# Two-layer block on one core: products of split fp32 operands become products of unsplit fp32 operands, and the down product is turned round

## The chip, the cores and the metric

One core of a Trainium2 chip runs the whole program. The metric is the time of one execution on the device, in microseconds.

## The reference, cut to what matters

Two layers act on x of shape (2, 512, 256). In each, a normalised copy of x passes an attention-like branch s and a gating branch g, and x becomes x + s * silu(g). All inputs are float32.

```python
x = L0_attn_hidden_states
xn = _layernorm(x, axis=-1)
s = _L0_attn_ref(xn, ...)
g = _silu(_L0_ffn_ref(xn, ...))
x = x + s * g
xn = _layernorm(x, axis=-1)
s = _L1_attn_ref(xn, ...)
g = _silu(_L1_ffn_ref(xn, ...))
x = x + s * g
```

Layer 0's attention has 16 heads of 16 with rotary embedding. For each query it keeps its own block of 32 keys and the best others, four in all, by the product with the mean key of a block; then come a causal softmax, the weighted values, a root-mean-square normalisation for each head and the output projection. Layer 0's gating branch is a mixture of experts: a router picks 2 of 8 experts of width 176, a shared expert has width 352, and each computes

```python
g = silu(einsum('td,edh->teh', x, w_gate)) * einsum('td,edh->teh', x, w_up)
routed = einsum('teh,ehd,te->td', g, w_down, comb)
shared = silu(x @ sw_gate) * (x @ sw_up) @ sw_down
```

Layer 1's attention branch is a gelu branch times a convolved branch that runs through a gated linear recurrence over the 512 tokens of each batch; its gating branch picks one of 8 edits for each token and applies it.

## The kernel before

Everything is written out by hand for the five engines and tied by semaphores. TensorE computes in products with a 128x128 stationary operand and up to 512 moving columns. To multiply float32 operands, the kernel splits an operand into a high part of type fp32r and the remainder of the same type, and `split_matmul` (lines 147 to 151) adds three products: high by high (line 149), high by low (line 150) and low by high (line 151). ScalarE makes a high part by a copy with a cast, and GpSimd or VectorE subtracts it from the original for the remainder.

Layer 0 starts with the normalisation on VectorE (line 586), TensorE's transposes (852), the high part of xT on ScalarE (461), the remainder on VectorE (591), and the split of the projection weights on ScalarE and GpSimd (457, 382). `project` (857) gives queries and keys (512 columns) and values with router logits (264 columns) for eight tiles of 128 tokens. VectorE rotates them (602 to 606), GpSimd adds (409).

Then the loop over STEPS = 28 steps begins, two halves of 512 tokens by CH = 14 chunks of 128 hidden units (11 of routed experts, 3 of the shared one). A step s is on TensorE `gate_product` (988) into bank 3, `up_product` (1000) into bank 4 with the spread of the experts' weights into bank 5 (1013), and, one step late, `down` of step s - 1 in two halves (1016). ScalarE takes the tanh of bank 3 (537), VectorE forms s2 (798) and uv (807 or 810) and the result gb (812 or 814), or GpSimd does the last product (422) in steps 5 to 15 of routed experts. gb is split too: gh on ScalarE (555), from step 16 = DVE_STEP on VectorE (819), and gl on GpSimd (426). The chunk's weights come in with one load of 384 KB (452) into two buffers `wr`, and are split into `wh` (474, from step 16 on 794) and `wl` (388), three buffers each. In `down` a tile of gh or gl with 128 tokens is stationary and the 256 columns of the down weights move, so the result y has tokens on partitions: a half is two tiles of three products.

Between these products stand SLOTS = 4 slots a step, in which the attention runs in an order given by constants at lines 86 to 101. Slots 0 to 3 and 12 to 15 transpose the rotated queries and keys of batch 0 and 1 (880), cut them into three bf16 parts (ScalarE 505, 509, 513, VectorE 617, GpSimd 404) and SP writes these to DRAM and reads them back as stacked operands QS and KS (330, 343, 346). Slots 6 and 18 compute the block gates (890), slots 6 to 11 and 20 to 30 the selection on VectorE (646, 649, 652), slots 14 and 34 the transposes of the selection's bias (900), which ScalarE copies (480) and SP sends through DRAM into QS (319, 322). From slot 20 to 63 `scores_by_query` (918) gives score units to VectorE, which takes their maxima (687). From slot 64 on `scores_by_key` (937) gives units to ScalarE's exp (530), `values_sum` (963) multiplies them with V, and after each group of four heads VectorE copies (707, 713) and normalises the output: sums (728 to 733), the inverse root on GpSimd (393), the scaling (738, 739).

After the loop the output is transposed (1075), split (568 on ScalarE, 836 on VectorE) and multiplied with the split output weights (1085); VectorE copies y (774), ScalarE takes its tanh (492), VectorE forms silu (780) and the product with the output (841), and GpSimd adds x (444). A block of its own holds layer 1: its normalisation (1307 to 1317), transposes (1478), split (1219, 1210, 1223, 1323) and a copy xT (1326), the two input products `branch_in` (1481), a small product for the edits (1530, 1534, 1540), convolution (1357, 1359), the gates' products of unsplit fp32 operands at line 1510, the recurrence (1420 to 1430) and the output product at line 1522, unsplit as well.

## Time and profile before

| | |
|---|---|
| three runs | 424.27, 424.85 and 425.32 us, median 424.85 |
| profiled execution, first to last instruction (span) | 422.4 us |
| median less that span | 2.4 us |
| TensorE products, busy | 348.9 us (83%), 2028 records |
| TensorE weight loads, busy | 240.3 us (57%) |
| VectorE, busy | 300.3 us (71%) |
| ScalarE, busy | 170.7 us (40%) |
| GpSimd, busy | 172.9 us (41%) |
| mean granted TensorE clock | 0.935 |
| read from HBM, written | 24.99 MB, 4.82 MB |

The profiled execution is known by its span; its own time as the three runs count it is not given, and the 2.4 us stand for what lies around it. The times are in microseconds unless marked ns. PE is TensorE, PEld its weight loads, DVE is VectorE, ACT is ScalarE, POOL is GpSimd, SP is SyncE. The end of a product is modelled, so products that follow each other overlap in the record, and the distance of their starts tells more than their lengths. A product of unsplit fp32 operands appears as two records, one of fp32r or bf16 operands as one. PEclk is the granted clock as a share of 2.4 GHz.

### The profile page before, as it was taken

The page shows a single profiled execution, that of the slowest core. Times are in us where ns is not written, and L with a number is a line of the kernel's source. Part 1 is how long each engine was busy: PE and PEld are TensorE (multiplying, and loading weights), DVE is VectorE, ACT ScalarE, POOL GpSimd, SP SyncE. Part 2 cuts the span into 40 slices and gives each one's busy share as a digit, 9 for nine tenths or more (in the row PEclk, how much of TensorE's full clock was granted, in tenths as well). Part 3 has the DMA queues.
Part 4 walks back from the last instruction along what each step waited for, and adds up shares of the span by engine and source line. Part 5 has one row for each costly group of instructions (what it writes and reads, how often), then busy time and mean ns, then how long its engine had stood idle before and what let it go on. Part 6 is the DMA issues. An engine that isn't in the chain of part 4 may idle for free. (4 is left out here: it accounts for less than half of the span.)

```text
span 422.4 us, 6057 instructions
## 1 busy us (share of the span) xinstructions
PE 348.9 (83%) x2028; PEld 240.3 (57%) x2028; DVE 300.3 (71%) x857; ACT 170.7 (40%) x305; POOL 172.9 (41%) x119
## 2 busy tenths in 40 slices
PE   0697767668779989999999999999682888996881
PEld 0586555546546657676665665656581776444641
DVE  3867489867997877894444764684668859758794
ACT  1422453551224323226444445544212475956610
POOL 5654283473444642554256526664536000000023
PEclk9999689697999999999999999999966789999898
DMA  8300168987793311212211141110006100000011
GB/s 267 74 23 21 50 160 178 163 141 182 183 180 88 87 47 44 70 37 52 63 43 42 40 137 39 39 37 2 1 2 216 48 0 2 0 1 0 2 50 50
DMA packets 17009, 30.20 MB, mean 71 GB/s; under 512 B 3140, under 2 KB 12012, under 8 KB 16556
## 3 DMA queue, kind: packets, MB, share of 16 engines
q1 hardware_dynamic: 12946, 18.80, 19.2%
q10 hardware_dynamic: 4032, 11.01, 9.0%
q8 instruction: 16, 0.26, 0.3%
q14 instruction: 15, 0.12, 0.1%
HBM read 24.99 MB, written 4.82 MB: 71 GB/s over the span
## 5 line engine op out<-in xcount | busy, mean ns | idle before, releaser
L388 POOL TENSOR_TENSOR wl<-wr,wh 128x768 fp32r<-128x768 f32 x28 | 51.2, 1829 | 65.3 <-ACT wh L474 49.1
L530 ACT ACTIVATE PT<-bank 128x512 f32<-128x512 f32 (+1 forms) x88 | 44.3, 557 | 39.5 <-PE bank L952 39.4
L687 DVE TENSOR_REDUCE mx<-bank 128x1 f32<-128x384 f32 (+3 forms) x88 | 52.2, 635 | 7.2 <-PE bank L934 6.9
L149 PE MATMUL bank<-xh,wh 128*128 128x512 f32 x112 | 50.7, 452 | 4.0 <-DVE gb L812 1.4
L426 POOL TENSOR_TENSOR gl<-gb,gh 128x512 fp32r<-128x512 f32 x28 | 36.5, 1302 | 37.5 <-DVE gh L819 24.9
L151 PE MATMUL bank<-xh,wl 128*128 128x512 f32 x112 | 45.7, 408 | 0.0
L150 PE MATMUL bank<-xl,wh 128*128 128x512 f32 x112 | 45.5, 407 | 0.0
L933 PE MATMUL bank<-KS,QS 112*128 112x128 bf16 (+3 forms) x128 | 32.9, 310 | 12.5 <-DVE mx L687 6.8
L1213 POOL TENSOR_TENSOR left<-xn,x 128x256 f32<-128x256 f32 x8 | 7.0, 898 | 85.1 <-DVE xn L1440 85.1
L149 PE MATMUL bank<-wh,gh 128*128 128x256 f32 x112 | 36.9, 329 | 0.5 <-POOL gl L426 0.5
L537 ACT ACTIVATE th<-bank 128x512 f32<-128x512 f32 x28 | 16.7, 597 | 45.9 <-PE bank L151 45.8
L798 DVE SCALAR_TENSOR_TENSOR s<-th,bank 128x512 f32<-128x512 f32 x28 | 19.1, 683 | 21.3 <-ACT th L537 21.3
L1510 PE MATMUL lbank<-u,w_ai 128*128 128x512 f32 x72 | 31.3, 593 | 1.9 <-issue 1.9
L150 PE MATMUL bank<-wl,gh 128*128 128x256 f32 x112 | 32.0, 286 | 0.0
L149 PEld LDWEIGHTS bank<-xh,wh 128*128 128x128 f32 x112 | 22.2, 198 | 17.2 <-issue 8.4
L151 PE MATMUL bank<-wh,gl 128*128 128x256 f32 x112 | 31.9, 285 | 0.0
L393 POOL TENSOR_TENSOR small<-small,mhalf 128x16 f32<-128x16 f32 x8 | 25.0, 3119 | 15.1 <-DVE small L733 15.1
L951 PE MATMUL bank<-QS,KS 115*128 115x512 bf16 (+3 forms) x128 | 30.3, 303 | 0.0
L933 PEld LDWEIGHTS bank<-KS,QS 112*128 112x128 bf16 x128 | 12.6, 99 | 28.4 <-DVE mx L687 17.4
L149 PEld LDWEIGHTS bank<-wh,gh 128*128 128x128 f32 x112 | 21.8, 194 | 9.9 <-issue 6.2
L934 PE MATMUL bank<-tri,ident_b 128*128 128x128 bf16 x128 | 25.0, 225 | 0.0
L151 PEld LDWEIGHTS bank<-xh,wl 128*128 128x128 f32 x112 | 21.9, 196 | 5.3
(233 smaller groups left out, 824.7 us busy)
## 6 DMA issues: line engine op xcount, KB each, us to landing
wr<-in_w_chunks_dram ACTq DMA_DIRECT2D x28, 384.0 KB, 3.1
KS<-parts_dram SPq DMA_DIRECT2D x12, 256.0 KB, 8.0
parts_dram<-wp SPq DMA_DIRECT2D x12, 128.0 KB
QS<-parts_dram SPq DMA_DIRECT2D x2, 768.0 KB
parts_dram<-x SPq DMA_DIRECT2D x12, 128.0 KB
w_ai<-in_w_ai_dram SPq DMA_DIRECT2D x1, 1152.0 KB, 6.6
x<-in_x_dram SPq DMA_DIRECT2D x2, 512.0 KB, 6.6
QS<-parts_dram SPq DMA_DIRECT2D x2, 512.0 KB
```

Of the source, the lines that this page charges most:

```text
L149: pe.matmul(out, l_hi, r_hi, start=start, stop=False, skip_group_check=skip)
L150: pe.matmul(out, l_hi, r_lo, start=False, stop=False, skip_group_check=skip)
L151: return pe.matmul(out, l_lo, r_hi, start=False, stop=stop, skip_group_check=skip)
L388: pool.tensor_tensor(wl[:, s % 3, :, :], wr[:, s % 2, :, :], wh[:, s % 3, :, :].bitcast(F32), ALU.subtract).then_inc(wl_ready, 1)
L393: pool.tensor_tensor(small[:, 2, :, :], small[:, 1, :, :], mhalf[:, 0:TB * HG].rearrange("p (i h) -> p i h", h=HG), ALU.pow).then_inc(rms_ ...
L426: pool.tensor_tensor(gl[:, s % 2, :], gb[:, :], gh[:, s % 2, :].bitcast(F32), ALU.subtract).then_inc(gl_ready, 1)
L530: act.activation(PT[:, k % 8, 0:n], bank[k % 2][:, 0:n], ACT.Exp, scale=float(DH) ** -0.5).then_inc(P_ready, 1)
L687: dve.tensor_reduce(mx[:, b * TB + i, heads[0]:heads[-1] + 1], bank[k % 2][:, 0:len(heads) * n].rearrange("p (h n) -> p h n", n=n), AX.X, ...
L933: pe.matmul(out, QS[0:R_MAX, b, h, i * P:(i + 1) * P], KS[0:R_MAX, b, h, 0:n], start=True, stop=False)
L934: ins = pe.matmul(out[:, n - P:n], ident_b[:, :], tri[:, 0, :], start=False, stop=True)
L951: pe.matmul(out, KS[0:R_ALL, b, h, j * P:(j + 1) * P], QS[0:R_ALL, b, h, j * P:S], start=True, stop=False)
L1510: ins = pe.matmul(bank[3 * g + p][:, :], w_ai[:, k, w], u[:, b, k, :], start=(k == 0), stop=(k == HT - 1))
```

## The change

Every product of split operands becomes one product of the unsplit float32 operands, and what made the parts is gone: the casts on ScalarE and VectorE and the subtractions on GpSimd and VectorE, with their buffers and semaphores. The chunks' weights have four buffers, and TensorE reads them where the load put them. gb has two buffers. In `down` the weights' tile of 128 columns is stationary and gb with its 512 tokens moves, so that a half is one product and the result has the 256 model columns on partitions. VectorE therefore copies it to yT, and at the end TensorE transposes silu's factor (16 transposes), which ScalarE copies to y. The banks of the output's transposes and of the output product are others. The test `pool_weighs` is written with B_SLOT // SLOTS, which is the 16 that DVE_STEP was. In layer 1 xT is made by ScalarE and VectorE, two tiles each, and `w_lr` has memory of its own.

```diff
@@ layer 0, ScalarE
             def load_chunk(s):
-                if s >= 2:
-                    act.wait_ge(wh_ready, s - 1)
-                    act.wait_ge(wl_ready, s - 1)
-                act.dma_start(wr[:, s % 2, :, :], a["w_chunks"][s % CH]).then_inc(w_in[s % 2], 16)
+                if s >= WBUF:
+                    act.wait_ge(down_done, s - WBUF + 1)
+                act.dma_start(wr[:, s % WBUF, :, :], a["w_chunks"][s % CH]).then_inc(w_in[s % WBUF], 16)
...
+            def gate_rows(n):
+
+                for k in range(2):
+                    act.wait_ge(yTT_ready, 2 * n + k + 1)
+                    act.copy(y[:, n * TB + 2 * k:n * TB + 2 * k + 2, :],
+                             bank[Y_BANKS[n][k]][:, :].rearrange("p (t d) -> p t d", d=D)).then_inc(y_ready, 1)
...
                 if s >= 1:
                     act.wait_ge(G_read, s)
+                    act.wait_ge(g_ready, s)
                 act.activation(th[:, :], bank[3][:, :], ACT.Tanh, scale=0.5).then_inc(th_ready, 1)
...
-                if s < DVE_STEP:
-                    split_chunk(s + 1)
...
-                if s < DVE_STEP:
-                    act.wait_ge(g_ready, s + 1)
-                    if s >= 2:
-                        act.wait_ge(down_done, s - 1)
-                    act.copy(gh[:, s % 2, :], gb[:, :]).then_inc(gh_ready, 1)
@@ layer 0, GpSimd
-                pool.wait_ge(gh_ready, s + 1)
-                if s >= 2:
-                    pool.wait_ge(down_done, s - 1)
-                pool.tensor_tensor(gl[:, s % 2, :], gb[:, :], gh[:, s % 2, :].bitcast(F32),
-                                   ALU.subtract).then_inc(gl_ready, 1)
@@ layer 0, VectorE
-                if s >= DVE_STEP and s + 1 < STEPS:
-                    dve.wait_ge(w_in[(s + 1) % 2], 16 * ((s + 1) // 2 + 1))
-                    dve.wait_ge(wl_ready, s + 1)
-                    dve.wait_ge(down_done, s - 1)
-                    dve.tensor_copy(wh[:, (s + 1) % 3, :, :], wr[:, (s + 1) % 2, :, :]).then_inc(wh_ready, 1)
...
-                if s >= DVE_STEP:
-                    dve.wait_ge(g_ready, s + 1)
-                    dve.wait_ge(down_done, s - 1)
-                    dve.tensor_copy(gh[:, s % 2, :], gb[:, :]).then_inc(gh_ready, 1)
@@ layer 0, TensorE
-                pe.wait_ge(wl_ready, s + 1)
+                pe.wait_ge(w_in[w], 16 * (s // WBUF + 1))
...
-                    ins = split_matmul(pe, bank[3][:, :], wh[:, w, k, 0:P], wl[:, w, k, 0:P],
-                                       xh[:, k, part], xl[:, k, part], k == 0, k == KD - 1)
+                    ins = pe.matmul(bank[3][:, :], wr[:, w, k, 0:P], xT[:, k, part], start=(k == 0), stop=(k == KD - 1))
...
-                pe.wait_ge(gl_ready, s + 1)
+                pe.wait_ge(g_ready, s + 1)
                 if c == 0 and s:
                     pe.wait_ge(y_read, 2)
-                for o in range(2):
-                    ins = split_matmul(pe, bank[6 + k][:, o * D:(o + 1) * D],
-                                       gh[:, s % 2, tokens(2 * k + o)], gl[:, s % 2, tokens(2 * k + o)],
-                                       wh[:, w, 2, :], wl[:, w, 2, :], c == 0 and o == 0, c == CH - 1, skip=True)
+                ins = pe.matmul(bank[6 + k][:, :], wr[:, s % WBUF, 2, tokens(k)], gb[:, s % 2, :],
+                                start=(c == 0), stop=(c == CH - 1))
...
+            def transpose_gate(n):
+
+                pe.wait_ge(yT_ready, n + 1)
+                if n == 0:
+                    pe.wait_ge(y_read, 2 * HALVES)
+                for k in range(2):
+                    for i in (2 * k, 2 * k + 1):
+                        for c in range(KD):
+                            ins = pe.transpose(bank[Y_BANKS[n][k]][:, (i % 2 * KD + c) * P:(i % 2 * KD + c + 1) * P],
+                                               yT[:, n, c, tokens(i)], ident[:, :])
+                    ins.then_inc(yTT_ready, 1)
...
+            transpose_gate(0)
             for n in range(2 * B):
...
-                ins.then_inc(onT_ready, 1)
-            pe.wait_ge(woh_ready, 1)
-            pe.wait_ge(wol_ready, 1)
+                ins.then_inc(onT_ready, 1)
+            transpose_gate(1)
+            pe.wait_ge(sem_wo, 16)
...
-                        ins = split_matmul(pe, bank[4 + n % 2][:, t % 2 * D:(t % 2 + 1) * D],
-                                           xh[:, c, tokens(t)], xl[:, c, tokens(t)],
-                                           wo_h[:, c, :], wo_l[:, c, :], c == 0, c == KD - 1, skip=True)
+                        ins = pe.matmul(bank[S_BANKS[n]][:, t % 2 * D:(t % 2 + 1) * D], xT[:, c, tokens(t)],
+                                        wo[:, c, :], start=(c == 0), stop=(c == KD - 1), skip_group_check=True)
@@ layer 1
-                        ins = split_matmul(pe, bank[first_bank + p][:, :], w_lr_h[:, k, w], w_lr_l[:, k, w],
-                                           xh[:, k, b * S:(b + 1) * S], xl[:, k, b * S:(b + 1) * S],
-                                           k == 0, k == KD - 1)
+                        ins = pe.matmul(bank[first_bank + p][:, :], w_lr[:, k, w], xT[:, k, b * S:(b + 1) * S],
+                                        start=(k == 0), stop=(k == KD - 1))
...
-            pe.wait_ge(wl_ready, 1)
-            pe.wait_ge(xl_ready, 2)
+            pe.wait_ge(w_in["lr"], 16)
+            pe.wait_ge(xT_copied, 2 * B)
             branch_in(0, 1, 4, R_ready)
-            pe.wait_ge(xT_copied, 2 * B)
```

## Rows read from the trace of the kernel before

**Rows 1.** Stage table: length, busy time of each engine, PEclk, DMA share, GB/s
```profile
18.17:38.18 20.01, 19.25 (x97) 16.59 (x97) 12.15 (x27) 4.84 (x18) 10.89 (x9) 1.00 0.07 24
38.18:96.21 58.03, 38.77 (x191) 30.12 (x191) 43.47 (x223) 26.26 (x44) 28.71 (x20) 0.84 0.65 132
96.21:151.24 55.03, 47.64 (x302) 32.70 (x302) 49.18 (x215) 15.27 (x24) 25.70 (x18) 0.96 0.59 133
151.24:298.26 147.02, 146.15 (x1063) 94.11 (x1062) 92.14 (x175) 63.14 (x120) 74.25 (x41) 1.00 0.17 50
...
302.67:318.80 16.13, 10.32 (x66) 9.88 (x64) 9.04 (x16) 3.19 (x5) 8.10 (x5) 0.79 0.00 1
318.80:422.40 103.60, 78.74 (x270) 50.56 (x270) 79.25 (x168) 53.47 (x89) 12.79 (x13) 0.88 0.12 37
```

**Rows 2.** Costliest groups of instructions: GpSimd's remainders of the chunks' weights
```profile
L388 POOL TENSOR_TENSOR wl<-wr,wh 128x768 fp32r<-128x768 f32 x28 | 51.2, 1829 | 65.3 <-ACT wh L474 49.1
```

**Rows 3.** TensorE's waits in the whole program: us in total, times, longest
```profile
PE bank L933 <- DVE mx L687: 6.8, 8, 1.6
PE bank L933 <- DMA QS<-bias_dram: 4.3, 1, 4.3
...
PE bank L149 <- POOL gl L426: 0.5, 1, 0.5
```

**Rows 4.** TensorE in order of time, step 21: gate product and half of down
```profile
236.81 0.50 PE L149 MATMUL bank<-xh,wh 128*128 128x512 f32 x1
...
238.32 0.34 PE L951 MATMUL bank<-QS,KS 115*128 115x384 bf16 x1
...
242.46 0.38 PE L149 MATMUL bank<-wh,gh 128*128 128x256 f32 x1
...
243.28 0.39 PE L951 MATMUL bank<-QS,KS 115*128 115x512 bf16 x1
```

**Rows 5.** Stage tables of line 1510 alone and line 1522 alone: TensorE, loads, PEclk
```profile
359.05:382.23 23.18, 23.18 (x54) 10.15 (x54) 1.00 0.00 0
...
406.70:408.40 1.70, 1.64 (x8) 1.44 (x8) 1.00 0.00 0
```

**Rows 6.** TensorE in order of time: one tile of the projections, start and length
```profile
24.50 0.39 PE L149 MATMUL bank<-wp_h,xh 128*128 128x512 f32 x1
...
25.89 0.28 PE L149 MATMUL bank<-wp_h,xh 128*128 128x264 f32 x1
...
26.62 0.39 PE L149 MATMUL bank<-wp_h,xh 128*128 128x512 f32 x1
```

**Rows 7.** Stage table of TensorE alone: length, busy time, PEclk
```profile
43.20:49.80 6.60, 4.77 (x17) 0.50 0.26 77
...
323.20:329.80 6.60, 4.06 (x16) 0.50 0.86 271
```

**Rows 8.** ScalarE in order of time, step 3: gh and the bias rows
```profile
81.51 0.62 ACT L555 CAST gh<-gb 128x512 fp32r<-128x512 f32 x1 [0.70 <-DVE gb L812]
82.04 1.00 ACT L480 COPY biasT<-bank 128x1024 bf16<-128x1024 bf16 x1
```

**Rows 9.** GpSimd and TensorE in order of time, the tail of layer 0
```profile
303.35 2.90 POOL L393 TENSOR_TENSOR small<-small,mhalf 128x16 f32<-128x16 f32 x1 [2.26 <-DVE small L733]
307.22 1.97 PE L1075 MATMUL bank<-ident,x 128*128 128x128 f32 x8 [3.52 <-DVE x L739]
...
314.48 4.10 POOL L444 TENSOR_TENSOR x<-KS,y 128x512 f32<-128x512 f32 x3 [0.46 <-DVE y L841]
```

**Rows 10.** Layer 1 in order of time, and two pieces of the last chain
```profile
340.08 0.64 PE L1530 MATMUL lbank<-w_f,md 128*16 128x136 f32 x4
341.75 0.21 DVE fcm L1365
357.13 1.82 ACT L1242 ACTIVATE left<-lbank,vec 128x512 f32<-128x512 f32 x3
359.05 7.98 PE lbank L1510 x18
```

195 lines of the change are left out of this document (66 added, 129 removed).

## The prediction

> **What bounds the kernel now.** I read the stage table first (busy time of each engine between chosen instants), then TensorE's instructions in order of time inside one step, then the waits, and last the ends of the two layers. The reader should see four different limits. From 18.2 to 38.2 us TensorE runs the projections almost without a gap [rows 1]. From 38.2 to 96.2 us it is busy 38.8 of 58.0 us: selection on VectorE and transfers through DRAM set the pace. From 96.2 to 151.2 us (steps 5 to 10) it is busy 47.6 of 55.0 us, and VectorE 49.2. From 151.2 to 298.3 us (steps 11 to 26 and both products of step 27) TensorE is busy 146.2 of 147.0 us at the full clock, while VectorE has 92, ScalarE 63 and GpSimd 74 us of work. So over a third of the span has TensorE as its only limit, and what the change does to TensorE's time counts there in full. The splitting that the change removes looks large on GpSimd (51.2 us for the weights' remainders alone [rows 2]), but in the stage that is TensorE's it hides: the whole program shows one 0.5 us wait of TensorE for a GpSimd remainder [rows 3].
>
> **The price of a product.** A product of split operands is three records. In step 21 the gate product starts at 236.81 and the score behind it at 238.32, 1.51 us for six records [rows 4]; six records of the same width in a run of products take 24.50 to 25.89, 1.39 us [rows 6]. So three cost 0.70 us and six 1.40, with about 0.1 us of entry after other work. A product of unsplit fp32 operands of the same shape stands in the second layer, line 1510: 9 calls for each of 2 gates and the first batch, 9 for the second batch make 27 calls and 54 records in 23.18 us, so 0.429 a record and 0.858 us a call [rows 5]. The gate product becomes 2 x 0.858 = 1.72 us, 0.32 more, and the up product likewise. The down product has 12 records of 256 columns; half of it runs from 242.46 to 243.28, 0.82 us, of which 0.71 is steady (six of 264 columns take 25.89 to 26.62, 0.73 [rows 6]) and the rest entry [rows 4]. Turned round it is one call of 512 columns a half, 0.86, so +0.145 a half. A step gains 0.32 + 0.32 + 0.29 = 0.93 us of TensorE time.
>
> Line 1510 is the nearest evidence, and the only one with this shape; the same 2 for 1 holds for 256 columns, 8 records in 1.70 us or 0.21 each [rows 5]. The Trainium skill, page "FP8 and Floating Point Precision", section "TensorE Precision Notes", says that true fp32 takes four passes through the array. That against three split products would be a third more, where the rows give 0.858 to 0.70, 23% more; a third on the old gaps would be a rival of its own, priced below.
>
> **Projections, 18.2 to 38.2 us.** The start does not move: TensorE's transposes run until the first product, and the split of the weights ended before. A tile takes 24.50 to 26.62, 2.12 us [rows 6]. After: four records of 0.429 and four of 264 columns at 0.22, 2.60. Eight tiles: +3.8, and as the first two ran at half speed, +4.0.
>
> **Steps 0 to 4, to 96.2 us.** Gate product 0 hides beside the router's chain on VectorE. Up product 0 does not: it runs at 1.2 GHz (stretch 43.2 to 49.8, granted 0.50 [rows 7]), four records of 0.86 for six of 0.43, +0.8 us, and the transposes of the key halves wait behind it. Against this, ScalarE loses the copy gh between the casts of the parts (0.62) and GpSimd the remainder gl (1.30) between its own: about 1.1 us earlier. The bias rows at 82.04 also no longer queue behind gh at 81.51 [rows 8], but their write then stands behind the key loads on the DMA queues, so I count nothing. TensorE's growth in steps 1 to 4 lies in its 19 idle us. The first scores wait 4.3 us for that last transfer [rows 3]. Net for the stage: -0.3. Bounds: -1.5 (casts and bias both pay) and +1.5.
>
> **Steps 5 to 10.** At most 6 x 0.93 = 5.6 us. TensorE waits for the maxima here (6.8 us in all [rows 3]) since VectorE also selects, so part is absorbed; the idle 7.4 us are in steps 5 to 8 and 10. I take half: +3.0, bounds 1.0 and 5.6.
>
> **Steps 11 to 27's up product.** 16 x 0.93 + 0.64 = 15.5. Little waits of a second score unit for its bank shrink when the down half gets longer, so I take 14.2, bounds 12 and 16.
>
> **The tail of layer 0, 298.3 to 318.8.** The chain is gb of step 27, the last head's output, its roots on GpSimd (303.35, 2.90 us), VectorE's scaling, TensorE's transposes at 307.22, 48 records of line 149 to 151 until 316.3, one VectorE product and GpSimd's sums until 318.6 [rows 9]. Removed: the copy gh and the wait for gl, so the roots start 1.2 us sooner. Added: 16 transposes of the silu factor, 8 of them between the output's transposes and the first output product, 0.8 us, or 1.6 at half clock, and the output product is 32 records of 0.21 [rows 5], 6.9 us, for 48 of 0.12, 5.7. ScalarE's copies of y fit beside it. If the clock stays up throughout, the tail ends 1.5 us sooner; if it falls as now (0.79 over the tail [rows 1]: some 6.8 us at half), 1.4 later. Transposes alone did not raise it: from 323.2 to 329.8 TensorE did only these, at 0.50 [rows 7]. I take +1.4.
>
> **Layer 1.** Its GpSimd remainder and ScalarE casts hide now behind the normalisation. The first product needs all of xT, +0.8 us for a VectorE copy behind the last transpose. The twelve calls of batch 0 take 10.3 us for 8.4, so the small product at 340.08 comes about 2.4 later, but the convolution that ends at 341.75 only 0.8 later: +1.3 at that meeting [rows 10]. With less of an idle gap there, the following small products may keep the full clock, -0.7 of a possible 1.5. In batch 1, +1.9 on TensorE stands against ScalarE, which finishes the last gelu at 358.95 and sets the gates' start at 359.05 [rows 10]; +0.7 is left. Sum +1.3, bounds 0 and 3.2.
>
> **Sum.** 4.0 - 0.3 + 3.0 + 14.2 + 1.4 + 1.3 = +23.6 us. Against the profiled span of 422.4 that is 446.0; 2.4 us lie between this span and the median, so 448.4 us.
>
> **Edits at nothing.** Four weight buffers let a load go when a step's down product is done; loads are issued at the same step as before and no TensorE wait for one is in the trace. The new wait for g_ready before the next tanh costs nothing as long as gb (GpSimd's in the maxima's stretch, 1.3 us) ends well before the next gate product, which the up product, the scores and a down half after gb leave room for. The weighing on GpSimd covers the same steps 5 to 15 as before: the renamed bound has the same value.
>
> **Rivals.** (a) *The split chain was the real pace.* In that stage the loop gb, copy, remainder, down would have set the period, hidden behind modelled record ends; taking about 2.6 us from a loop that spans two steps gives 1.3 a step back, 22 us in 17 steps, instead of the 14.2 lost: 448.4 - 14.2 - 22 = 412. It decides if this stage of 147.0 us gets shorter. Against it: record starts are back to back, and there is no wait. 5%. (b) *More cover.* The down halves vanish into waits for the banks in both passes (-2), steps 5 to 10 cost 1, the clock stays up in the tail (-2.9): 441 to 445, 10%. (c) *No cover early.* Steps 5 to 10 cost 5.6, the casts save nothing, layer 1 costs 3: 453, 8%. (d) *A third more.* Between other work every fp32 call costs 4/3 of its split triple, 0.93 instead of 0.858, since weight loads of two kinds stand in each call: a step then gains 1.41, which is 0.48 more in 17 steps and 2 in the projections and layer 1, 458 to 459. That is what the page's four passes make on the old gaps; 7%. (e) *Nothing measurable*: the growth is absorbed by idle time even in the stage where the trace shows none, 425, 3%. The forecast keeps 67%.
>
> **Numbers.** 448.4 us. The bounds of the unknown terms add to about -4 and +4 when not all fall one way; taking in (b) and (c) gives 442 to 454. A difference within 0.3% (1.3 us) can't be told from no change here. Faster 5%, same 3%, slower 92%.
>
> **What would show it.** Lines 149 to 151 gone; gate and up calls with two records 0.43 apart; steps 11 to 27's up product in about 161 us instead of 147; GpSimd's busy time down by about 95 us and the span still longer; the first scores near 100 us. Wrong would be: a steady record gap other than 0.43 in layer 0, TensorE gaps in the output pass, or steps that get shorter.

## The result and the profile after

The changed kernel takes 439.59 us (median of four runs, 438.16 to 440.58) against 425.09 us: 1.034 times as long, with a 95% interval of 1.029 to 1.039. The forecast was 448.4 us with a range of 442 to 454. The direction and the main term were right, the time was not: it lies 2.4 us below the range. The profiled execution took 438.16 us, the fastest of the four, with a span of 436.3 us. That is +13.9 us of span against a forecast of +23.6.

The stage table of the changed kernel, with the limits at the same instants of the work as in [rows 1] (first projection, first gate product, first scores, up product of step 11, end of step 27's up product; the fifth row leaves out step 27's down product as [rows 1] does):

```profile
14.61:36.36 21.75, 21.02 (x66) 12.01 (x65) 11.05 (x25) 4.33 (x18) 8.99 (x8) 1.00 0.07 23
36.36:99.41 63.05, 41.27 (x138) 19.69 (x138) 40.96 (x223) 18.95 (x33) 11.32 (x9) 0.87 0.61 126
99.41:155.18 55.77, 52.13 (x232) 23.44 (x233) 48.28 (x215) 7.51 (x12) 7.58 (x6) 0.97 0.64 126
155.18:315.13 159.95, 159.68 (x867) 70.50 (x866) 77.99 (x153) 56.47 (x110) 23.74 (x9) 1.00 0.15 46
319.30:334.20 14.90, 11.10 (x65) 9.41 (x64) 6.03 (x9) 4.95 (x9) 7.63 (x5) 1.00 0.01 2
334.20:436.30 102.10, 80.83 (x246) 44.73 (x246) 72.64 (x162) 51.09 (x86) 9.36 (x12) 0.92 0.11 38
```

Set against [rows 1] stage by stage, this is where the time went. "Before" and "after" are the lengths of the same piece of work.

| piece | before | after | change | forecast |
|---|---|---|---|---|
| start to first gate product | 38.18 | 36.36 | -1.8 | +4.0 |
| to the first scores (steps 0 to 4) | 58.03 | 63.05 | +5.0 | -0.3 |
| steps 5 to 10 | 55.03 | 55.77 | +0.7 | +3.0 |
| steps 11 to 27's up product | 147.02 | 159.95 | +12.9 | +14.2 |
| from there to layer 1 | 20.54 | 19.07 | -1.5 | +1.4 |
| layer 1 | 103.60 | 102.10 | -1.5 | +1.3 |
| sum | 422.4 | 436.3 | +13.9 | +23.6 |

Two things stand out. The one stage that is TensorE's alone behaves as argued. And all other terms are wrong by 2 to 6 us, the two largest with opposite signs: a head that was forecast longer and got shorter, and a stage of transfers that was forecast unchanged and took 5 us more.

One row needs care. Counted from its first instruction, layer 1 takes 101.9 us in this execution, and 100.3 to 104.3 us in those of the nine variants below that leave it unedited. So its -1.5 us can't be told from no change; only the first 9 us of the layer repeat closely (8.9 to 9.2).

TensorE in order of time inside step 21 of the changed kernel; columns as in [rows 4]. Here the view joins neighbouring records:

```profile
242.11 0.39 PE L944 MATMUL bank<-combT,ksel 64*128 64x512 bf16 x1
242.43 0.39 PE L883 MATMUL bank<-QS,KS 115*128 115x512 bf16 x1
...
243.44 1.12 PE L953 MATMUL bank<-gb,wr 128*128 128x512 f32 x2
244.40 0.38 PE L883 MATMUL bank<-QS,KS 115*128 115x512 bf16 x1
...
247.74 1.98 PE L928 MATMUL bank<-xT,wr 128*128 128x512 f32 x4
249.56 0.33 PE L883 MATMUL bank<-QS,KS 115*128 115x384 bf16 x1
```

The gate product holds TensorE from 247.74 to 249.56, 1.82 us for four records, where [rows 4] had 1.51 for six. Half of down takes 0.96 us here. Over the whole stage the median goes from 1.511 to 1.821 us for a gate or up product (+0.31) and from 0.812 to 0.912 for half of down (+0.10).

TensorE's longest waits in the changed kernel, to compare with [rows 3]:

```profile
PE bank L865 <- DMA QS<-bias_dram: 11.7, 1, 11.7
...
PE bank L865 <- DVE mx L633: 2.9, 6, 1.0
```

The wait for the bias rows grew from 4.3 to 11.7 us. The 1.8 us gained in the head are lost in it, and more. The wait for the maxima fell from 6.8 to 2.9 us: longer products filled waits that were there.

### The profile page after: what moved, and what is told of

It is laid out like the page before. It is cut to its first block and busy times, and to the rows that moved or that the text cites. A ratio compares the mean times of both kernels' runs of the same rounds, so it can differ in the third digit from the quotient of the medians.

```text
span 436.3 us, 4995 instructions
## 1 busy us (share of the span) xinstructions
PE 373.6 (86%) x1636; PEld 184.4 (42%) x1636; DVE 266.8 (61%) x820; ACT 146.0 (33%) x271; POOL 76.4 (18%) x60
## 5 line engine op out<-in xcount | busy, mean ns | idle before, releaser
L633 DVE TENSOR_REDUCE mx<-bank 128x1 f32<-128x384 f32 (+3 forms) x88 | 52.3, 636 | 15.5 <-PE bank L866 15.1
L953 PE MATMUL bank<-gb,wr 128*128 128x512 f32 x112 | 60.7, 628 | 0.0
L939 PE MATMUL bank<-xT,wr 128*128 128x512 f32 x112 | 57.3, 636 | 2.2 <-ACT combT L499 1.1
L928 PE MATMUL bank<-xT,wr 128*128 128x512 f32 x112 | 54.5, 609 | 1.2 <-DVE rot_b L552 0.7
L865 PE MATMUL bank<-KS,QS 112*128 112x128 bf16 (+3 forms) x128 | 32.2, 307 | 15.6 <-DMA QS<-bias_dram 11.7
L369 POOL TENSOR_TENSOR small<-small,mhalf 128x16 f32<-128x16 f32 x8 | 24.1, 3014 | 103.7 <-DVE small L679 103.7
L939 PEld LDWEIGHTS bank<-xT,wr 128*128 128x128 f32 x112 | 20.3, 200 | 23.5 <-issue 19.7
L928 PEld LDWEIGHTS bank<-xT,wr 128*128 128x128 f32 x112 | 19.5, 192 | 21.5 <-issue 20.6
L395 POOL TENSOR_TENSOR gb<-uv,th 128x512 f32<-128x512 f32 x8 | 10.1, 1264 | 100.3 <-DVE uv L743 100.3
L866 PE MATMUL bank<-tri,ident_b 128*128 128x128 bf16 x128 | 24.9, 224 | 0.0
L884 PE MATMUL bank<-tri,ident_b 128*128 128x128 bf16 x128 | 24.0, 219 | 0.0
L908 PE MATMUL bank<-PT,V 128*32 128x512 f32 (+3 forms) x256 | 23.0, 443 | 0.0
L953 PEld LDWEIGHTS bank<-gb,wr 128*128 128x128 f32 x112 | 17.4, 193 | 11.0 <-issue 6.3
L1417 PE MATMUL lbank<-xT,w_lr 128*128 128x512 f32 x48 | 21.0, 594 | 0.9 <-DVE xT L1253 0.9
L1436 PEld LDWEIGHTS lbank<-u,w_ai 128*128 128x128 f32 x72 | 13.6, 190 | 17.9 <-issue 17.6
```

The lines of the kernel that those rows point to most:

```text
L369: pool.tensor_tensor(small[:, 2, :, :], small[:, 1, :, :], mhalf[:, 0:TB * HG].rearrange("p (i h) -> p i h", h=HG), ALU.pow).then_inc(rms_ ...
L633: dve.tensor_reduce(mx[:, b * TB + i, heads[0]:heads[-1] + 1], bank[k % 2][:, 0:len(heads) * n].rearrange("p (h n) -> p h n", n=n), AX.X, ...
L865: pe.matmul(out, QS[0:R_MAX, b, h, i * P:(i + 1) * P], KS[0:R_MAX, b, h, 0:n], start=True, stop=False)
L866: ins = pe.matmul(out[:, n - P:n], ident_b[:, :], tri[:, 0, :], start=False, stop=True)
L884: ins = pe.matmul(out[:, 0:P], ident_b[:, :], tri[:, 1, :], start=False, stop=True)
L928: ins = pe.matmul(bank[3][:, :], wr[:, w, k, 0:P], xT[:, k, part], start=(k == 0), stop=(k == KD - 1))
```

## The experiments

Times of different kernels are compared with the kernel before, run on the same chip. It gave medians of 424.4 to 425.6 us, so the medians of variants may be set side by side to about 1 us. Where a stage is compared, it is that of one profiled execution of each kernel.

**1. The subtractions back on GpSimd.** An operation that nobody reads, at the place of the one removed, in both layers.

```
                 pool.tensor_tensor(rstd[:, tb], ve[:, tb], mhalf[:, 0:TB], ALU.pow).then_inc(rstd_ready, 1)
+            pool.wait_ge(sem_wp, 16)
+            pool.tensor_tensor(spare[:, :, :], wp[:, :, :], wp[:, :, :], ALU.subtract)
...
+            pool.wait_ge(w_in["lr"], 16)
+            pool.tensor_tensor(spare[:, :, :], w_lr[:, :, :], w_lr[:, :, :], ALU.subtract)
```

> The changed kernel with one GpSimd subtraction over the projection weights (128x1552) put back behind the two inverse roots, and one over the second layer's weights (128x1536), both writing to a tile that nobody reads. Theory: the head of each layer got shorter because GpSimd's subtraction no longer runs beside VectorE's eight normalisations. Then these take about 6.0 us again instead of 2.83 (in both layers), the first projection starts near 18 us instead of 14.6, the first product of layer 1 about 2.3 us later, the clock rises later, and the time grows by 4 to 6 us over the changed kernel if nothing else hides it; part of it may vanish in the wait for the bias rows before the first scores, since that transfer is slower than the products before it: then +2 to +4. Rival: the head got shorter because ScalarE's cast of the weights and the remainders of the transposed input are gone from it. Then the eight normalisations stay at 2.8 us and the first projection near 14.6, and the time stays within 0.3%.

Measured: 444.92 us, 5.3 more than the changed kernel. The first projection starts at 17.02 us for 14.61 (18 was expected), and in layer 1 the first product comes 11.2 us after the layer's first instruction for 8.9. The eight normalisations take 5.14 us for 2.83, where 6.0 was expected. VectorE's group of eight normalisations in three kernels (before, changed, this run), each line with the shortest, median and longest duration in ns:

```profile
L586 DVE TENSOR_SCALAR x<-x,mv,rstd x8: 400/406/3574, 10.8 to 16.4; 128x256 f32<-128x256 f32 x8
```

```profile
L537 DVE TENSOR_SCALAR x<-x,mv,rstd x8: 406/409/413, 10.7 to 13.1; 128x256 f32<-128x256 f32 x8
```

```profile
L540 DVE TENSOR_SCALAR x<-x,mv,rstd x8: 403/406/2716, 10.7 to 15.4; 128x256 f32<-128x256 f32 x8
```

The reader should look at the median and the maximum together. The eight are not slowed evenly: seven take 0.41 us as ever, and one takes 3.57 us beside a subtraction of 3.66 us, or 2.72 us beside one of 2.77. These are the two subtractions:

```profile
12.70 3.66 POOL L382 TENSOR_TENSOR wp_l<-wp,wp_h 128x1552 fp32r<-128x1552 f32 x1 [0.45 <-ACT wp_h L457]
```

```profile
11.96 2.77 POOL L369 TENSOR_TENSOR spare<-wp 128x1552 f32<-128x1552 f32 x1
```

One VectorE instruction was blocked for about as long as GpSimd's lasted. Layer 1 shows the same, before, changed and in this run:

```profile
L1317 DVE TENSOR_SCALAR xn<-x,mv,rstd x8: 401/404/3535, 322.8 to 328.3; 128x256 f32<-128x256 f32 x8
```

```profile
L1249 DVE TENSOR_SCALAR xn<-x,mv,rstd x8: 407/408/412, 338.2 to 340.6; 128x256 f32<-128x256 f32 x8
```

```profile
L1255 DVE TENSOR_SCALAR xn<-x,mv,rstd x8: 401/406/2683, 341.6 to 346.3; 128x256 f32<-128x256 f32 x8
```

The Trainium skill, page "SBUF — State Buffer", section "Who interferes with whom", gives a rule for it: VectorE in its two-port mode and GpSimd share a pair of ports, whoever issues first holds it for the whole instruction, and the other blocks. By that rule one GpSimd instruction costs its own length once, and both traces show that; in which mode VectorE ran, no trace here shows. Slowing each other down evenly would have stretched several of the eight. The theory stands, its rival (ScalarE's cast) falls, since that cast was not put back.

**2. The first batch's bias rows on another queue.** ScalarE issues the write and the read back, in place of SyncE, where they stand behind six key loads.

```
             stack_parts(0, range(4))
-            stack_bias(0)
             stack_parts(1, range(4))
...
+                if q == BIAS_SLOT[0] + 1:
+                    act.wait_ge(biasT_read, 1)
+                    for f in range(2):
+                        act.dma_start(bias_dram[0, :, f * 8:(f + 1) * 8, :].rearrange("n h t -> h n t"),
+                                      biasT[:, f, :]).then_inc(bias_out, 16)
+                if q == BIAS_SLOT[0] + 3:
+                    act.wait_ge(bias_out, 32)
+                    act.dma_start(QS[R_BIAS:R_MAX, 0, :, :], bias_dram[0]).then_inc(q_stacked[0], 16)
```

> The changed kernel with the first batch's bias rows sent (write and read back) from ScalarE's queue in place of SyncE's, where they stand behind six key loads of 256 KB. Theory: the 11.7 us wait before the first scores is the queue behind the key loads; the write now lands within 3 us of its issue at about 80 us, the read is issued before 90, and the first scores wait only for the key loads: they start 3 to 6 us earlier, at 93 to 96 us, and the time falls by 2 to 5 us, since the steps behind have idle TensorE time but VectorE is the bound there. Rival: the 16 DMA engines are simply full until 95 us (share .9 and more); another queue changes the order but not the end, the first scores stay at 98 to 100 us and the time within 0.3%.

Measured: 440.73 us, and the first scores at 102.0. The theory of the queue fell. ScalarE in order of time:

```profile
80.36 1.17 ACTq L478 DMA_DIRECT2D bias_dram<-biasT  x1
...
95.48 0.35 ACTq L482 DMA_DIRECT2D QS<-bias_dram  x1
95.95 0.60 ACT L504 ACTIVATE th<-bank 128x512 f32<-128x512 f32 x1 [12.57 <-DMA bias_dram<-biasT]
```

On a queue of its own, with no key load ahead of it there, a write of 256 KB still took 15 us, with a DMA share of 0.93 over that time, and now ScalarE's tanh stood behind the wait as well. But the edit did a second thing. SyncE no longer waited for the bias rows, so it issued the second batch's six writes of parts, 128 KB each, from 81.48 us on, where the changed kernel issues them from 95.74:

```profile
81.48 8.28 SPq L316 DMA_DIRECT2D parts_dram<-wp  x6
```

So the run shows that a queue of its own is not enough. How soon the write would land without these 768 KB beside it was not tested.

**3. Chunks 2 to 6 loaded during the projections.** Seven weight buffers; no 384 KB load is issued between 44 and 88 us.

```
-WBUF = 4
+WBUF = 7
...
             for t in range(T):
                 values(t)
+                if 2 + t < WBUF:
+                    load_chunk(2 + t)
...
-                if s + 2 < STEPS:
+                if WBUF <= s + 2 < STEPS:
                     load_chunk(s + 2)
```

> The changed kernel with seven weight buffers instead of four and the loads of chunks 2 to 6 issued during the projections, when the DMA engines are idle, so that no 384 KB load is issued between 44 and 88 us. Theory: the changed kernel's loads at 81.5 and 69.3 us go between the key loads and the bias rows and take about 2 us each of full DMA engines; without them and the two before, the key loads are issued earlier by 1 to 2 us and the first scores start at 93 to 96 us instead of 99.4; time down by 3 to 5 us. Rival: the chain of stacked parts (write, read, write, read) is bound by its own bytes and latencies; then the first scores start within 1 us of 99.4 and the time stays the same.

Measured: 432.18 us, 7.4 less than the changed kernel, and the first scores at 94.81 us for 99.41. In the profiled executions 6.1 us of span are gained, 4.6 of them by the first scores and 1.5 in layer 1, which the edit does not touch and which varies by more than that. SyncE's issues in the changed kernel and in this run:

```profile
77.22 2.63 SPq L332 DMA_DIRECT2D KS<-parts_dram  x6
79.90 1.20 SPq L305 DMA_DIRECT2D bias_dram<-biasT  x2
95.39 0.31 SPq L308 DMA_DIRECT2D QS<-bias_dram  x1
```

```profile
74.49 2.63 SPq L332 DMA_DIRECT2D KS<-parts_dram  x6
79.03 1.20 SPq L305 DMA_DIRECT2D bias_dram<-biasT  x2
90.28 0.31 SPq L308 DMA_DIRECT2D QS<-bias_dram  x1
```

The key loads are issued 2.7 us sooner, and from them to the read of the bias rows it is 15.8 us, not 18.2.

**4. Which of the loads.** Two runs, one without the two loads that fall between keys and bias rows, one (the edit of run 3 with four buffers) without the two that fall before the stacked queries.

```
-                if s + 2 < STEPS:
+                if s not in (4, 5) and s + 2 < STEPS:
                     load_chunk(s + 2)
...
                     act.copy(th[:, :], bank[5][:, :]).then_inc(weights_read, 1)
+                if s == 5:
+                    load_chunk(6)
+                    load_chunk(7)
```

> The changed kernel with the chunk loads of steps 4 and 5 (at 81.5 and 87.7 us, 384 KB each) held back behind step 5's copy of the weights, to about 100 us; the four earlier loads stay. Theory: what made the first batch's bias rows late is the loads between the key loads and the bias rows; then the bias rows' write takes 11 to 13 us instead of 15.5, the first scores start at 95 to 98 us instead of 99.4 to 102, and the time falls by 2 to 5 us. Rival: the write of the bias rows stands behind the key loads in its own queue, and what made it later is bytes moved before 80 us (loads of steps 0 to 3); then the first scores stay at 99 to 102 us and the time within 0.5%, or the new burst of two loads at 100 us costs 1 us in the second batch's transfers.

> The changed kernel with only chunks 2 and 3 loaded during the projections (they were issued at 44.6 and 54.8 us), four weight buffers as they are. Theory of the loads in between: these two end before the stacked parts start (58.8 us), so the first scores stay at 99 to 102 us and the time within 0.5%. Rival, bytes before 80 us: the queries' and keys' stack starts up to 2 us sooner and the first scores with it, time down by 1 to 3 us.

Measured: holding the two back made the time 448.87 us, 9.3 more, although the first scores came at 98.52. The loads were issued at 104.30, behind the second batch's queries, and the gate product of step 6 had to wait for its weights:

```profile
PE bank L868 <- DMA QS<-bias_dram: 10.0, 1, 10.0
PE bank L931 <- DMA wr<-in_w_chunks_dram: 7.8, 1, 7.8
```

I had put the cost of that burst at 1 us; it was a new wait of 7.8. Loading chunks 2 and 3 early gave 435.93 us, 3.7 less, with the first scores at 97.67, where my theory of "the loads in between" said no change.

The intervals between three issues of SyncE tell where a load costs something. "Loads" are those of 384 KB; run 2, whose bias rows are read from another queue, is left out of the second interval.

| interval | loads in it | us |
|---|---|---|
| queries' read to keys' read | none (run 3 and three of run 9) | 16.0 to 16.6 |
| | two, 6 and 15 us behind the first issue (kernel before, run 8) | 17.3, 17.7 |
| | two, 1 to 3 and 10 to 12 us behind it (changed kernel and nine variants) | 18.3 to 19.8 |
| keys' read to bias rows' read | none (a_hold_loads, three of run 9) | 15.6 to 16.0 |
| | one, 10 to 14 us behind the first issue (kernel before, runs 3 and 8) | 15.8 to 15.9 |
| | two, the first 3 to 6 us behind it (changed kernel and seven variants) | 17.2 to 18.8 |

The changed kernel's value in the last row is 18.2, and these are the two issues in a_hold_loads, 16.0 us apart:

```profile
78.47 2.63 SPq L332 DMA_DIRECT2D KS<-parts_dram  x6
94.43 0.31 SPq L308 DMA_DIRECT2D QS<-bias_dram  x1
```

So between keys and bias rows a load 3 to 6 us behind the first issue goes with 1 to 3 us more for the chain, and a single one 10 us or more behind it costs nothing that shows. The place of the loads is tied to the steps on ScalarE, and the loads came 2 to 6 us sooner. That of step 4 moved from 10.8 us behind the keys' issue (87.0) to 4.3 us behind it (81.5), and that of step 5 from 93.0, behind the bias rows' read, to 87.7, so that the changed kernel has two loads between keys and bias rows, not one. That of step 1 moved from 58.0 to 54.8, 0.8 us behind the last write of the queries' parts; the queries were then issued at 58.80 for 58.91 before, although their parts were written 2.3 us sooner. The stage's +5.0 us divide so: 1.7 up to the queries' issue (counted from the first gate product), 1.1 from queries to keys, 2.3 from keys to bias rows, and -0.1 behind. That a load displaces others when it moves is shown by these runs; that nothing else adds to the delay is not. The first scores of a_hold_loads lie only 0.8 us below the lowest that the unchanged transfers gave (99.3 to 101.8 in six executions), so for that run the interval from keys to bias rows is the firmer evidence.

**5. The gate product twice, and one call more in the up product.** To see how much cover steps 5 to 10 have. TWICE holds steps 5 to 10 and 16 to 20, MORE holds 5 to 7 and 16 to 20.

```
-                for k in range(KD):
+                for k in range(KD) if s not in TWICE else (0, 1, 0, 1):
                     ins = pe.matmul(bank[3][:, :], wr[:, w, k, 0:P], ...)
```

```
+                if s in MORE:
+                    pe.matmul(bank[4][:, :], wr[:, w, 0, P:2 * P], xT[:, 0, part], start=True, stop=True)
                 for k in range(KD):
                     ins = pe.matmul(bank[4][:, :], wr[:, w, k, P:2 * P], ...)
```

> The changed kernel with the gate product computed twice in steps 5 to 10 (six times) and in steps 16 to 20 (five times), each 1.72 us more of TensorE by the steady 0.43 us a record. Theory: steps 16 to 20 have TensorE as their only limit, so these five cost 8.6 us, while in steps 5 to 10 VectorE's selection and maxima set the pace and TensorE has up to 7 idle us, so that of 10.3 us added only 2 to 6 show between th of step 6 and th of step 11. Rival (cover nowhere, what my bound of 5.6 us for these steps assumed): 10.3 us show there too. Second rival (the output pass has slack): under 7 us show in steps 16 to 20.

> The changed kernel with one fp32 call more (0.86 us) ahead of the up product in steps 5, 6, 7 and in steps 16 to 20. Theory: in steps 5 to 7 VectorE's selection and maxima set a period of 10.3 us and the products have about 1 us of cover a step, so the 0.93 us that the change adds there hid; 0.86 more in the up product shows 0 to 0.3 us a step, and in steps 16 to 20 it shows in full, 0.86 a step, 4.3 us. Rival: the cover is used up by the change already; then steps 5 to 7 also grow by 0.8 to 0.9 each, or by more where the granted clock falls for it, as in the run a_gate_twice (3.4 us for 1.72 added).

Measured: 460.94 us and 446.24 us, one execution each. What counts is the starts of the tanh in the steps. In steps 16 to 20 each kernel's step grows by its added calls: 1.71 or 1.72 us with the gate product twice, 0.85 to 0.87 with one call more. So 0.858 us a call, the price taken from [rows 5], holds between other work, and steps 16 to 20 have no slack. In steps 5 to 7 the extra call in the up product shows nothing at all: from the tanh of step 6 to that of step 11 it is 47.4 us in both kernels, with the extra calls of steps 6 and 7 inside. But the second gate product costs 9.6 us between the same two points, where only four of the six lie (6.9 us of added products): far over the 2 to 6 of my theory. The stage table from the tanh of step 6 to that of step 9 in that run:

```profile
112.30:149.60 37.30, 33.77 (x128) 15.52 (x127) 26.29 (x130) 4.53 (x8) 3.79 (x3) 0.91 0.55 103
```

The granted clock is 0.91 here: it was 1.2 GHz from 119.0 to 122.4 us and from 132.7 to 136.1. The periods that begin with the tanh of steps 6 and 7 hold one such stretch each and are each 3.4 us longer for 1.72 added. Half of down takes 1.82 us in the first stretch (119.35 to 121.17), for 0.96 at 2.4 GHz. A stretch of 3.4 us at half speed holds 1.7 us of work, so up to 1.7 us of each 3.4 can be the clock's (an estimate from these rows). The other two periods grew by 1.2 and 1.7 us. Cover is therefore not one number for a stage. My reading of it, from the order of time: the up product ends over a microsecond before VectorE comes to it (step 7: 122.9 and 124.43 us in the changed kernel), but the gate product is followed by ScalarE's tanh, which VectorE takes up at once, so that the change's 0.3 us still hid and what goes beyond shows. The two runs differ in size as well as in place (1.72 us in the one product, 0.86 in the other), and no run adds 0.86 us to the gate product alone, so this reading is not shown; nor is it shown why the clock fell.

**6. The tail's pause.** Work for GpSimd ahead of the last inverse roots, so that the output's second transposes come later; once one subtraction of 128x768, once two.

```
                 pool.wait_ge(rms_in, w + 1)
+                if w == B * NG - 1:
+                    pool.tensor_tensor(spare[:, :], wr[:, 0, :, :]..., wr[:, 0, :, :]..., ALU.subtract)
                 pool.tensor_tensor(small[:, 2, :, :], ...
```

> The changed kernel with a GpSimd subtraction of 128x768 (nobody reads it) ahead of the last head's inverse roots in the tail of layer 0, 1.3 to 1.9 us, so that TensorE's transposes of the output come that much later, as they did before the change. Theory: the clock stayed up in the changed kernel's tail because TensorE's pause there is 1.5 us and not 3.5. Then with the pause near 3.5 us the granted clock falls to half again in the tail, and the tail takes its 1.9 us and 2 to 3 us more: span 439 to 441 against 436.3. Rival: the clock is held up by the transposes of the silu factor between; then the tail grows by the 1.3 to 1.9 us alone, at the full clock.

> As the run a_roots_late, with two subtractions of 128x768 ahead of the last inverse roots, so that TensorE's pause between the first and the second batch's output transposes grows from the 1.42 us of that run to 2.9 us, near the 3.5 us of the kernel before. Theory: the length of TensorE's one pause in the tail decides; then the granted clock falls to half (1.2 GHz) before the output products and they and the second transposes take 2 to 3 us more: the tail is 2.9 + 2 to 3 us longer than in the changed kernel. Rival: the tail stays at full clock here too, and only the 2.9 us show; then it is not this pause that made the clock fall before the change.

Measured: 442.75 us with one subtraction and 445.57 us (one execution) with two. With one, TensorE's pause between the two halves of the output's transposes is 1.42 us and not the 3.5 expected, the clock stays at 2.4 GHz, and layer 1 starts 1.4 us later counted from the tanh of step 27; the rest of its span's growth lies elsewhere (2 us in the first scores, 2 in layer 1), where nothing was edited. With two:

```profile
324.24 1.04 PE L1024 MATMUL bank<-ident,x 128*128 128x128 f32 x8
328.82 1.97 PE L1024 MATMUL bank<-ident,x 128*128 128x128 f32 x8 [3.54 <-DVE x L692]
330.58 1.91 PE L973 MATMUL bank<-ident,yT 128*128 128x128 f32 x8
332.29 8.16 PE L1036 MATMUL bank<-wo,xT 128*128 128x256 f32 x32
```

```profile
327.70:334.50 6.80, 5.68 (x22) 5.23 (x23) 1.99 (x3) 2.35 (x4) 0.14 (x1) 0.50 0.00 0
```

The pause is 3.54 us, the same as before the change ([rows 9]: 3.52), and in its last 1.2 us the granted clock falls to 1.2 GHz for 6.8 us; eight transposes take 1.97 us, as they did before. The tail grew by 6.0 us for some 3 us of added work. In run 7 a pause of 2.52 us did not bring the clock down. The other traces agree. All six executions with a pause of 3.5 us between the output's transposes (the kernel before, its four variants, this run) have 3.4 or 6.8 us at 1.2 GHz in the tail, and the ten whose longest pause there is 1.5 to 2.5 us have none. So the length of TensorE's idle stretch goes with the fall here, and the transposes of the factor beside it do not prevent it.

**7. The down product turned back**, in fp32: four calls of 256 columns a step, no transposes of the factor.

```
-                ins = pe.matmul(bank[6 + k][:, :], wr[:, s % WBUF, 2, tokens(k)], gb[:, s % 2, :], ...)
+                for o in range(2):
+                    ins = pe.matmul(bank[6 + k][:, o * D:(o + 1) * D], gb[:, s % 2, tokens(2 * k + o)],
+                                    wr[:, s % WBUF, 2, :], start=(c == 0 and o == 0), ...)
```

> The changed kernel with the down product not turned round: gb stationary, the chunk moving with 256 columns, four fp32 calls a step for two of 512 columns, tokens on the partitions, and no transposes of the silu factor in the tail. Theory: a call of 256 columns is two records of 0.21 us, so a step's down product stays at 1.7 to 1.8 us plus 0.1 to 0.2 of entry, and 28 steps cost between 0 and +5 us, the tail is 1 to 1.8 us shorter by the 16 transposes, if TensorE's clock stays up there: 438 to 443. Rival: turning is what kept the step short (weight loads of fp32 in each call of 256 columns do not hide behind 0.21 us): over 0.4 us a step, 447 and more.

Measured: 437.65 us, 1.9 less than the changed kernel, where 438 to 443 was expected; the two intervals against the kernel before overlap (1.023 to 1.036 and 1.029 to 1.039). The trace is clearer: the steps of the output pass are the same to 0.02 us, and the tail is 1.1 us shorter. Turning the product round bought nothing in the steps and costs the transposes.

**8. The kernel before, with its subtractions held back.** The inverse of run 1.

```
+            pool.wait_ge(xn_ready, T)
             pool.wait_ge(wph_ready, 1)
...
+            pool.wait_ge(xn_ready, T)
             pool.tensor_tensor(w_lr_l[:, :, :], ...
```

> The kernel before (split products) with GpSimd's subtraction for the projection weights, and the one for the second layer's weights, held back until VectorE's eight normalisations are done. Theory: these two subtractions doubled the normalisations (6.0 us instead of 2.8) when they ran beside them. Then the normalisations take 2.8 us, the transposes end near 15 us instead of 18.2, the first projection starts at 15 to 17 us (the subtraction itself now ends about 16.5), the first product of layer 1 comes 1 to 2.5 us sooner, and the time falls by 1.5 to 4.5 us, to 421 to 423.5. Rival: in the kernel before, the first product waits for the subtraction anyway, so holding it back only moves the wait: no change within 0.3%, or up to 1 us slower.

Measured: 423.13 us, a ratio of 0.997 with an interval of 0.993 to 1.001, so no change can be told by the medians; 1.5 to 4.5 us were expected. The trace shows both sides: the eight normalisations take 2.84 us, the first projection starts at 17.05 for 18.17, the profiled span is 420.3 for 422.4, and TensorE now waits for the subtraction instead:

```profile
PE bank L149 <- POOL wp_l L383: 2.3, 1, 2.3
PE lbank L149 <- POOL w_lr_l L1212: 2.2, 1, 2.2
```

**9. The kernel before, with early loads.** Its memory has no room for four more buffers, so chunks 2 to 5 went into a stack that is not used until 99 us: the second batch's keys (b_early_loads, and b_both with the edit of run 8), or its queries (b_both_q, with the edit of run 8; shown). With the keys' stack the constant rows of the second batch's keys are also loaded behind the added wait.

```
+        def chunk(s):
+            return QS[:, 1, 3 * (s - 2):3 * (s - 1), :].bitcast(F32) if 2 <= s < 6 else wr[:, s % 2, :, :]
...
+                        if b and not which and first == 0:
+                            sp.wait_ge(wl_ready, 6)
```

> The kernel before with chunks 2 to 5 loaded during the projections into the second batch's key stack, which is not written before 105 us, and chunk 6 in step 0: no 384 KB load is issued between 50 and 92 us. Theory: the chunk loads share full DMA engines with the stacked parts, keys and bias rows of the first batch; without them the first scores start 3 to 5 us earlier than at 96.2 (their wait of 4.3 us mostly goes), and the time falls by 2.5 to 5 us, to 420 to 422.5. Rival: this only mattered in the changed kernel, where one load more fell between key loads and bias rows; then the first scores start within 1 us of 96.2 and the time stays the same.

> Both edits to the kernel before. If both theories hold and the early transfers follow the earlier start, the two gains add: 416 to 420 us, faster than both kernels. If the first scores are bound by the transfers alone, the head's gain vanishes in their wait and only layer 1's 1 to 2.5 us adds to the gain of the loads: 419 to 421.

> The kernel before with both subtractions held back as in the run b_pool_waits, and chunks 2 to 5 loaded during the projections, now into the second batch's query stack in place of its key stack, so that the constant rows of the keys are loaded at the start as before; chunk 6 in step 0. Theory: b_early_loads was slower only because the constant rows (304 KB in 1 KB packets) were moved in front of the second batch's keys, which cost 6 us at steps 9 and 10 while steps 5 to 9 had come 2 us sooner. With the constants back at the start, th of step 6 comes at 102 to 104 us (before 106.2), th of step 11 at 148 to 150 (before 152.9), and the time is 418 to 421, faster than both kernels. Rival: the loads held out of the first batch's transfers fall into the second batch's (its queries wait for chunk 5's remainder, or loads 7 and 8 catch its bias rows), and steps 9 and 10 still lose what was gained: 422 to 426.

Measured: 430.13 us with the keys' stack (ratio 1.012, 1.004 to 1.020) and 428.40 with both edits (1.008, 1.004 to 1.011), where 416 to 422.5 had been expected. The first scores came at 94.34 and 93.88, 2 us sooner, but from the tanh of step 9 to that of step 11 6 to 7 us were given back. With the queries' stack and the constants in place that loss is gone: 421.90 us, ratio 0.991 (0.988 to 0.994), below both kernels. The moved constants are the likely cause of the loss; the stack changed with them, so the two are not told apart. The steps of this last run come when those of run 8 do (tanh of step 11 at 151.9 and 151.8 us, where 148 to 150 was expected), so in the traces the gain is that of the subtractions. By the medians it is 0.6% better than run 8, which the traces do not explain. The rival of b_early_loads is the better account: early loads help the changed kernel by 7.4 us, and the one before by little or nothing.

## Why the prediction was wrong, point by point

**The price of a product: right.** 1.72 us for gate or up between other work was 1.82 with its entry, and the difference to the split product +0.31 for +0.32 forecast. Run 5 measures a call at 0.86 us in place. Half of down was forecast at +0.145 and is +0.10, since the entry after other work that a split half had (0.10 us) is smaller for the two records. Rival (d), a third more, is out: 0.858 us a call is 23% more than three split products.

**Steps 11 to 27: right, 12.9 for 14.2, inside its bounds.** The 34 gate and up products grew by 9.8 us in sum and the 32 halves of down by 3.4; all else got 0.3 us shorter. Rival (a), the split chain as the real pace, is out: the stage got longer and TensorE is busy 159.68 of 159.95 us.

**Projections: the step that failed first.** "The start does not move: TensorE's transposes run until the first product, and the split of the weights ended before." I asked only who releases the first product. I did not ask what else ran beside VectorE's normalisations, though the group's mean of 802 ns held one instruction of 3.57 us. What the runs showed in its place: VectorE's normalisation stood blocked beside GpSimd's subtraction, and without it the first projection starts 3.6 us sooner. Runs 1 and 8 show it from both sides. The other 2.2 us of the miss are the clock's. Before, the first 4.4 us of the projections ran at 1.2 GHz (until 22.6 us). In the profiled execution after the change the clock rose at 14.2 us, while TensorE did nothing but fp32 transposes, so no projection ran at half speed; I had counted on two slow tiles, and for the tail I wrote "Transposes alone did not raise it". This part is in part luck: in nine other executions with the same start the clock rose at 15.5 to 17.2 us, when the first products had begun. The products themselves cost what was said, 2.61 us a tile for 2.60.

**Steps 0 to 4: the step that hid the first.** "... but their write then stands behind the key loads on the DMA queues, so I count nothing." The chain of transfers from the parts to the first scores had no slack, and I priced only what the engines did. The loads of the chunks are tied to the steps on ScalarE; moved forward, they fell among the transfers, and the interval from keys to bias rows grew from 15.8 to 18.2 us. Runs 3 and 4 show it: without the two loads there it is 16.0, and with five early loads the first scores come at 94.81. The two errors, -5.8 and +5.3, nearly cancel: the first scores were forecast "near 100 us" and came at 99.4, for reasons that were wrong twice. "Edits at nothing" named the loads too, and looked only at whether TensorE waits for a load, not at whom the load makes wait.

**Steps 5 to 10: mis-sized, 0.7 for 3.0.** Half of the bound was taken for want of a reason. The traces show that in steps 5 to 7 (period 10.3 us in both kernels) the whole growth of 0.93 us a step is covered, and run 5 that 0.86 us more in the up product is too. Why the growth of the later steps nearly cancels (step 10 got 0.5 us shorter) stays open. The bound of 1.0 us on the low side was already too high.

**The tail: the alternative that I named.** "If the clock stays up throughout, the tail ends 1.5 us sooner" is what happened: -1.5. The step that failed is the choice of the other case, from "Transposes alone did not raise it", which was read in layer 1. The roots on GpSimd start 3.8 us after step 27's up product for 5.1 before, about the 1.2 us that I took from the copy and the remainder (part of it is again a blocked instruction: VectorE's product at 299.98 took 1.38 us beside the remainder gl, and the same product 0.43 after the change), and TensorE's longest pause fell from 3.5 to 1.5 us. Run 6 shows that the fall of the clock goes with this length.

```profile
299.69 1.40 POOL L426 TENSOR_TENSOR gl<-gb,gh 128x512 fp32r<-128x512 f32 x1 [2.56 <-DVE gh L819]
299.98 1.38 DVE L739 TENSOR_TENSOR x<-KS,onorm 128x256 f32<-128x256 f32 x1
```

```profile
320.84 1.06 PE L966 MATMUL bank<-ident,yT 128*128 128x128 f32 x8 [1.47 <-DVE yT L720]
321.74 2.13 PE L1017 MATMUL bank<-ident,x 128*128 128x128 f32 x16
```

**Layer 1: -1.5 for +1.3.** The same blocked instruction: the first product comes 8.9 us after the layer's first instruction instead of 11.2, and run 1 brings back 11.2. I wrote "Its GpSimd remainder and ScalarE casts hide now behind the normalisation"; the remainder stood in its way. The rest of the layer is 0.7 us longer in this execution, where the forecast had 1.3, but the layer varies by 4 us from execution to execution without an edit, so this rest says nothing about the forecast.

**The sum.** Stage by stage the span came out -5.8, +5.3, -2.3, -1.3, -2.9 and -2.8 us off the forecast, -9.7 in all. The medians are 8.8 us apart (439.59 for 448.4): the median after lies 3.3 us above the profiled span, where I had added 2.4. My range added bounds around terms whose mechanism I took as known; the errors that mattered were in mechanisms given no bound at all. Rival (b) came nearest with 441 to 445, and with two of the causes: little cost in steps 5 to 10, and a clock that stays up in the tail. It had neither the head nor the transfers.

## What to carry to other kernels

When an instruction is removed, look at what ran on other engines in the same microseconds, and compare the longest with the median of each group: a mean can hide one instruction that was blocked for the whole of the removed one's length. When steps come earlier, list the transfers that are issued with them, and see into whose transfer they now fall: here a load on another queue was charged to the chain where it fell early into one of its transfers, and not where it fell late. And measure cover separately for each product of a step: 0.86 us more in one product was free here, and 1.72 us more in another was not.

## What the runs showed of the hardware that was not expected

- One GpSimd subtraction over 128x1552 values (2.77 or 3.66 us) stretches one VectorE normalisation of 0.41 us to 2.72 or 3.57 us, and leaves its neighbours at 0.41 us.
- A 256 KB write took 15 us from its issue at a DMA share of 0.93, on a queue whose last transfer before it had been issued 10.7 us earlier; two 384 KB loads, each 3.1 us by the median in the output pass, took 11.6 us when issued behind the second batch's queries, and left a product waiting 7.8 us.
- A 384 KB load 3 to 6 us behind the issue of the 1.5 MB key read goes with 1 to 3 us more up to the next link of the chain; one 10 to 14 us behind it with nothing.
- The granted clock went from 1.2 to 2.4 GHz during sixteen fp32 transposes that were TensorE's only work (at 14.2 us in the profiled run of the changed kernel, where the distance of their starts goes from 0.21 to 0.11 us). In the tail it fell in all six executions with a pause of 3.5 us, within 2 us of the pause's end, and in none of the ten whose longest pause was 1.5 to 2.5.
- A product of unsplit fp32 operands with 512 columns is two records of 0.43 us at 2.4 GHz in the projections, the steps and layer 1, and the down product as four calls of 256 columns costs the step the same as two of 512.
- The profiled executions of the changed kernel and of its five variants with the same first 90 us have their first scores anywhere from 99.3 to 101.8 us, and layer 1 without an edit takes 100.3 to 104.3 us. Steps 11 to 14, in contrast, repeat to 0.02 us in all of them.
